# First loads as fewer, longer rows, with context and key weights at the head of the queue, in a decoder layer on one core

## The diff under test

The host lays the inputs out so that each load writes a whole row per partition: `wq`, `up_w`, `down_w`, `fc2_w`, `expert_w` with the row index first; the context, the two cross-attention weights `xwk_t` and `xwq_t`, and gamma and beta already repeated; `fc1` and the gate in one array, the two weights of `vout` in one, and the output bias and gain inside the table `tab`. Loads that were two or four become one or two: `wq` comes in halves, not quarters. The queue asks first for the context and the key weights, then for `xt` and `wq`. The table WHEN is new for every engine; in the first pair `keys` 0 and 1 and `keys_turn` 0 now stand ahead of `project_in`, and on ScalarE the splits of the context and of `xwk` come ahead of those of `xt` and `wq`. The arithmetic of each operation is as before.

```diff
     "pe": {
-        "project_in": [[91, 106], ...
-        "k_turn": [[121], ...
-        "keys": [[134, 164, 188, 214, 240, 266, 293, 326], ...
-        "keys_turn": [[169, 192, 218, 259, 272, 314, 331, 352], ...
-        "fold": [[335, 357, 455, 536, 592, 661]],
+        "keys": [[67, 91, 124, 165, 190, 238, 286, 324], ...
+        "keys_turn": [[95, 129, 186, 207, 247, 282, 339, 370], ...
+        "project_in": [[109, 133], ...
+        "k_turn": [[148], ...
+        "fold": [[265, 303, 496, 548, 579, 661]],
...
     "act": {
-        "x_high": [[31], ...
-        "split_wq": [[42, 53, 64, 75]],
-        "c_high": [[96], ...
-        "split_xw": [[107, 481]],
-        "key_exp": [[148, 178, ...
+        "c_high": [[36], ...
+        "split_xw": [[45, 125]],
+        "x_high": [[52], ...
+        "split_wq": [[69, 74, 87, 93]],
+        "key_exp": [[80, 114, ...
...
             def load_c(p):
                 cs_l.wait(sp, p, 0)
-                for twice in range(2):
-                    sp.dma_start(c2[twice * SEQ:(twice + 1) * SEQ], ctx[p].rearrange("(b c) n -> c b n", b=2))\
-                        .then_inc(c_load.sem, 16)
+                sp.dma_start(c2[:], ctx[p]).then_inc(c_load.sem, 16)
...
+            load_c(0)
+            sp.dma_start(ek[:, 1, :], xwk_t).then_inc(ld_xwk, 16)
             load_xt(0)
-            for k in range(KC):
-                sp.dma_start(wq_sb[:, k, :], wq[k * P:(k + 1) * P, :]).then_inc(ld_wq[k], 16)
-            load_c(0)
-            for twice in range(2):
-                sp.dma_start(ek[twice * XD:(twice + 1) * XD, 1, :], xwk_t).then_inc(ld_xwk, 16)
+            for h in range(2):
+                ks = slice(h * KC // 2, (h + 1) * KC // 2)
+                sp.dma_start(wq_sb[:, ks, :], wq[:, ks, :]).then_inc(ld_wq[h], 16)
             sp.dma_start(tab[:], tables).then_inc(ld_tab, 16)
...
-            sp.dma_start(bout[:], xb_out.partition_broadcast(P)).then_inc(ld_xb, 16)
-            for b in range(2):
-                sp.dma_start(bcol[b * SEQ:(b + 1) * SEQ, :], xb_out.rearrange("(o n) -> o n", n=1)).then_inc(ld_xb, 16)
-                sp.dma_start(gcol[b * SEQ:(b + 1) * SEQ, :], xg.rearrange("a c n -> (a c) n")).then_inc(ld_xb, 16)
+            sp.dma_start(eqt[0:XD, 1].rearrange("p k n t -> p (k n t)"), xw_vo).then_inc(ld_xwv, 16)
+            sp.dma_start(mt[:].rearrange("p k b o -> p (k b o)"), xwq_t).then_inc(ld_xwq, 16)
             load_ct(0)
...
-            for k in range(KC):
-                sp.dma_start(up_sb[:, k, :], up_w[k * P:(k + 1) * P, :]).then_inc(ld_up[k], 16)
-            sp.dma_start(gate_sb, gate_w.rearrange("(k p) n -> p k n", p=P)).then_inc(ld_gate, 16)
-            sp.dma_start(fc1_sb, fc1_t.rearrange("(l p) k -> p l k", p=P)).then_inc(ld_fc1, 16)
-            sp.dma_start(expert_sb, expert_w.rearrange("(l p) m -> p l m", p=P)).then_inc(ld_fc1, 16)
-            sp.dma_start(gamma[:], ln_gamma.partition_broadcast(P)).then_inc(ld_gb, 16)
-            sp.dma_start(beta[:], ln_beta.partition_broadcast(P)).then_inc(ld_gb, 16)
+            for h in range(2):
+                ks = slice(h * KC // 2, (h + 1) * KC // 2)
+                sp.dma_start(up_sb[:, ks, :], up_w[:, ks, :]).then_inc(ld_up[h], 16)
+            sp.dma_start(fc1_gate_sb, fc1_gate).then_inc(ld_fc1, 16)
+            sp.dma_start(expert_sb, expert_w).then_inc(ld_expert, 16)
+            sp.dma_start(gb[:], gamma_beta).then_inc(ld_gb, 16)
...
             def split_wq(k):
-                act.wait_ge(ld_wq[k], 16)
+                act.wait_ge(ld_wq[k // 2], 16)
                 copy(wq_hi[:, k], wq_sb[:, k, :]).then_inc(hi_a, 1)
...
-        "ctx": ctx, "ctx_t": ctx.reshape(PAIRS, P, KC, P).transpose(0, 3, 2, 1),
-        "wq": _np.concatenate([v["attn_Wkv"], v["attn_Wq"]], 1),
+        "ctx": _np.tile(ctx.reshape(PAIRS, 2, SEQ, DM).transpose(0, 2, 1, 3), (1, 2, 1, 1)),
+        "ctx_t": ctx.reshape(PAIRS, P, KC, P).transpose(0, 3, 2, 1),
+        "wq": rows_first(_np.concatenate([v["attn_Wkv"], v["attn_Wq"]], 1), KC),
```

More of the change, by code:

```diff
@@ L39 @@
     "sp": {
[L40 to L45, removed]
+        "load_ct": [[0], [690], [1134], [1554], [2394], [2666], [3221], [3765]],
@@ L46 @@
+        "load_xt": [[1], [118], [337], [680], [1339], [1784], [2389], [2634]],
+        "late_loads": [[108, 1124]],
+        "load_x": [[109], [113], [1129], [1516], [2054], [2629], [3184], [3770]],
+        "load_c": [[110], [123], [685], [1139], [1789], [1869], [2639], [3189]],
+        "store": [[2007], [2644], [3195], [3594], [4186], [4441], [4632], [4799]],
     },
     "pe": {
-        "project_in": [[91, 106], [482, 501], [842, 857], [1395, 1415], [1954, 1978], [2462, 2481], [3011,
-            3031], [3550, 3570]],
@@ L84 @@
[L84 to L95, removed]
+        "keys": [[67, 91, 124, 165, 190, 238, 286, 324], [365, 392, 438, 487, 514, 565, 600, 634], [759, 807,
[3 rows of a table added]
@@ new lines @@
+        "keys_turn": [[95, 129, 186, 207, 247, 282, 339, 370], [434, 458, 478, 523, 570, 596, 630, 811], [956,
[3 rows of a table added]
+        "project_in": [[109, 133], [443, 462], [816, 835], [1377, 1396], [1902, 1921], [2413, 2433], [2972,
+            2992], [3518, 3538]],
+        "k_turn": [[148], [477], [851], [1421], [1963], [2448], [3012], [3558]],
+        "q_turn": [[155], [492], [858], [1442], [1984], [2466], [3052], [3580]],
+        "scores": [[170, 213], [527, 614], [880, 939], [1486, 1582], [2002, 2092], [2524, 2598], [3078, 3153],
+            [3611, 3712]],
@@ new lines @@
+        "vout": [[196]],
+        "prob_turn": [[234, 261, 298, 320], [657, 678, 711, 735], [1154, 1168, 1235, 1256], [1618, 1682, 1776,
+            1798], [2137, 2170, 2283, 2296], [2716, 2754, 2813, 2859], [3228, 3244, 3404, 3418], [3836, 3868,
+            3920, 3966]],
+        "fold": [[265, 303, 496, 548, 579, 661]],
+        "values": [[293, 333], [705, 749], [1229, 1271], [1757, 1817], [2199, 2315], [2773, 2878], [3263, 3437],
+            [3899, 4004]],
+        "project": [[348, 374], [763, 781], [1307, 1329], [1832, 1854], [2357, 2378], [2907, 2937], [3466,
+            3483], [4019, 4036]],
@@ new lines @@
+        "context": [[398], [984], [1517], [2055], [2630], [3184], [3728], [4207]],
+        "queries": [[483, 518, 574, 605, 648, 699, 740, 802], [871, 915, 960, 1020, 1080, 1113, 1158, 1303],
[3 rows of a table added]
+        "queries_turn": [[543, 610, 643, 694, 754, 798, 831, 876], [935, 1041, 1076, 1108, 1277, 1298, 1368,
[4 rows of a table added]
+        "combine": [[684], [1047], [1568], [2127], [2679], [3234], [3780], [4257]],
+        "attend": [[716, 896], [1210, 1423], [1738, 1965], [2333, 2540], [2883, 3094], [3443, 3627], [3874,
+            4116], [4344, 4439]],
@@ new lines @@
+        "o_turn": [[922], [1451], [1993], [2567], [3123], [3656], [4144], [4465]],
+        "o_return": [[970], [1502], [2040], [2614], [3170], [3708], [4192], [4512]],
+        "x2_turn": [[1032], [1553], [2112], [2665], [3248], [3794], [4252], [4551]],
+        "routing": [[1061, 1094], [1603, 1635], [2155, 2174], [2720, 2739], [3275, 3307], [3821, 3840], [4277,
+            4291], [4572, 4587]],
+        "hidden": [[1126, 1172], [1654, 1700], [2209, 2255], [2785, 2831], [3326, 3372], [3924, 3970], [4306,
+            4376], [4601, 4629]],
@@ L96 @@
+        "hidden_turn": [[1204, 1261], [1732, 1802], [2287, 2305], [2868, 2964], [3413, 3422], [3961, 4058],
+            [4363, 4430], [4657, 4666]],
+        "shared": [[1239, 1281, 1351, 1460], [1781, 1880, 1941, 2023], [2449, 2471, 2497, 2576], [3013, 3030,
+            3056, 3131], [3563, 3585, 3660, 3686], [4071, 4093, 4149, 4175], [4408, 4470, 4487, 4517], [4671,
+            4688, 4705, 4723]],
     },
     "dve": {
-        "split_wq": [[48, 60, 71, 82]],
-        "values_by_pair": [[108], [499], [859], [1415], [1971], [2482], [3029], [3571]],
@@ L112 @@
[L112 to L118, removed]
@@ L126 @@
-        "fold": [[519, 646, 782, 894]],
-        "query_max": [[535, 568, 620, 658, 709, 744, 804, 844], [926, 957, 981, 1018, 1125, 1203, 1249, 1302],
[3 rows of a table removed]
-        "query_sub": [[542, 576, 639, 670, 724, 758, 811, 851], [933, 965, 988, 1069, 1178, 1210, 1271, 1328],
[3 rows of a table removed]
-        "query_sum": [[556, 607, 664, 690, 750, 798, 825, 877], [951, 1035, 1084, 1131, 1216, 1255, 1308, 1344],
[3 rows of a table removed]
-        "query_rec": [[582, 619, 676, 708, 757, 810, 850, 893], [963, 1042, 1091, 1177, 1223, 1277, 1315, 1356],
[3 rows of a table removed]
-        "key_scale": [[730], [1231], [1675], [2286], [2783], [3410], [3908], [4304]],
@@ new lines @@
+        "split_wq": [[79, 86, 94, 100]],
+        "values_by_pair": [[126], [460], [835], [1394], [1919], [2432], [2992], [3538]],
+        "score_max": [[186, 192, 230, 262], [545, 557, 655, 661], [897, 903, 1111, 1139], [1533, 1543, 1652,
+            1677], [2038, 2053, 2118, 2151], [2545, 2551, 2647, 2659], [3099, 3105, 3211, 3225], [3628, 3634,
```

(157 more changed lines are left out.)

142 lines of the change are left out of this document (26 added, 116 removed), and 90 rows, old and new, of the table WHEN.

## What the kernel has to compute

```python
x = layernorm(x + attn(x, Wq, Wkv, Wo))             # 32 heads of 16, one shared key/value head, causal, ALiBi bias
x = layernorm(x + xattn(x, ctx_4096, Wq, Wkv, Wout, b_out, g))
x = layernorm(x + ffn(x, ...))

def xattn(x, context, Wq, Wkv, Wout, b_out, g):     # the 64 tokens are the channels, the 512 features the positions
    q = einsum('oc,bcn->bon', Wq, x)
    k, v = split(einsum('oc,bcn->bon', Wkv, context), 2, axis=1)
    q = softmax(split_heads(q), axis=-2) * scale    # 8 heads of 64, over a head's channels
    k = softmax(split_heads(k), axis=-1)            # over the 512 positions
    ctx = einsum('bhdn,bhen->bhde', k, v)
    out = einsum('bhde,bhdn->bhen', ctx, q)
    out = einsum('oc,bcn->bon', Wout, out.reshape(b, h * e, n)) + b_out
    return norm_over_channels(out) * g

def ffn(x, ...):                                    # 8 experts, top 2
    routing_weights, _ = top_k(x @ gate_w, 2)
    shared = (relu(x @ up_w) ** 2) @ down_w
    routed = ((x @ fc1_w @ expert_w) * sum(routing_weights)) @ fc2_w
    return layernorm(shared + routed) * gamma + beta
```

## The kernel as it stood

| | before |
|---|---|
| median of 3 runs | 506.47 us (505.64 to 507.59) |
| profiled execution | 504.69 us |
| its span in the trace | 502.9 us |
| TensorE matmul busy | 464.4 us (92%) |
| VectorE / ScalarE / GpSimd busy | 370.9 / 283.0 / 173.2 us |
| DMA moved | 22.74 MB, mean 45 GB/s |

### One profiled run, no edit

One profiled execution on the slowest core, in us unless ns is written; L12 is line 12 of the kernel. 1 busy time (PEld: TensorE's weight loads), 2 busy tenths in 40 slices (PEclk: granted clock), 3 DMA queues, 4 the chain that ended last, 5 costly groups with the idle time before them and its releaser, 6 DMA issues.

```text
span 502.9 us, 8312 instructions
## 1 busy us (share of the span) xinstructions
PE 464.4 (92%) x2960; PEld 310.7 (62%) x2960; DVE 370.9 (74%) x789; ACT 283.0 (56%) x563; POOL 173.2 (34%) x178
## 2 busy tenths in 40 slices
PE   2979999889999999999999999999999999999593
PEld 2544765647775775658675777558675775585371
DVE  3755899987578957599588958896688976875433
ACT  4575787657663765547654565547653665444020
POOL 1221145357434334224333433342242433423211
PEclk9999999999999999999999999999999999999787
DMA  8950201002702100020100400120000200000000
GB/s 231 358 178 7 80 1 42 2 2 57 216 2 61 46 1 1 0 83 4 42 1 22 104 2 2 42 64 1 1 2 0 65 1 1 23 1 6 17 21 21
DMA packets 12154, 22.74 MB, mean 45 GB/s; under 512 B 2129, under 2 KB 2513, under 8 KB 11985
## 3 DMA queue, kind: packets, MB, share of 16 engines
q1 hardware_dynamic: 12112, 22.21, 14.5%
HBM read 20.11 MB, written 2.10 MB: 44 GB/s over the span
## 4 chain that ended last, share of the span: by engine, by line
PE 78%; DVE 11%; ACT 5%; issue 3%; POOL 2%; DMA 1%; SPq 0%; POOLq 0%; ACTq 0%; DVEq 0%
PE bank L514 45%; PE bank L522 17%; PE bank L694 5%; PE bank L659 4%; PE bank L600 3%; PE bank L594 1%; PE bank L666 1%; PE bank L617 1%; DMA cw<-in_wq 1%; DVE x L955 1%; ACT ekt L1070 1%; DVE cs L802 1%; DVE eq L930 1%; ACT eqt L1070 1%; DVE norms L807 1%
## 5 line engine op out<-in xcount | busy, mean ns | idle before, releaser
L1336 POOL TENSOR_TENSOR eq<-eq,qrec 128x512 f32<-128x512 f32 x64 | 70.6, 1102 | 149.2 <-DVE qrec L939 149.1
L1070 ACT ACTIVATE ekt<-bank 128x512 f32<-128x512 f32 x64 | 38.2, 596 | 43.3 <-PE bank L659 21.6
L925 DVE TENSOR_REDUCE qmax<-bank 128x8 f32<-128x512 f32 x64 | 43.5, 679 | 23.4 <-PE bank L514 23.1
L514 PE MATMUL bank<-down_sb,cw 128*128 128x512 f32 x128 | 59.7, 594 | 0.0
L1070 ACT ACTIVATE eqt<-bank 128x512 f32<-128x512 f32 x64 | 38.2, 596 | 36.9 <-PE bank L522 33.6
L1173 ACT ACTIVATE ek<-bank,kneg 128x512 f32<-128x512 f32 x64 | 43.9, 686 | 26.2 <-DVE kneg L911 25.8
L911 DVE TENSOR_REDUCE kneg<-bank 128x1 f32<-128x512 f32 x64 | 43.6, 681 | 20.1 <-PE bank L514 19.7
L935 DVE TENSOR_REDUCE qsum<-eq 128x8 f32<-128x512 f32 x64 | 43.3, 676 | 13.2 <-ACT eq L1191 12.7
L930 DVE TENSOR_TENSOR eq<-bank,qmax 128x512 f32<-128x512 f32 x64 | 43.8, 684 | 11.4 <-PE bank L522 10.8
L1329 POOL TENSOR_TENSOR prob<-prob,srec 128x512 f32<-128x512 f32 x32 | 33.5, 1049 | 52.5 <-DVE srec L889 52.5
L1191 ACT ACTIVATE eq<-eq 128x512 f32<-128x512 f32 x64 | 40.1, 628 | 18.9 <-DVE eq L930 18.4
(11 more groups left out here) (132 smaller groups left out, 1072.6 us busy)
## 6 DMA issues: line engine op xcount, KB each, us to landing
c<-in_ctx SPq DMA_DIRECT2D x16, 256.0 KB, 5.0
xt_in<-in_xt SPq DMA_DIRECT2D x8, 256.0 KB, 2.5
ct<-in_ctx_t SPq DMA_DIRECT2D x8, 256.0 KB, 3.0
x<-in_x SPq DMA_DIRECT2D x8, 256.0 KB, 4.7
down_sb<-in_up_w SPq DMA_DIRECT2D x4, 512.0 KB, 8.5
down_sb<-in_down_w SPq DMA_DIRECT2D x1, 2048.0 KB, 10.7
out<-cw SPq DMA_DIRECT2D x8, 256.0 KB, 2.0
cw<-in_wq SPq DMA_DIRECT2D x4, 272.0 KB, 4.2
```

The lines of the kernel that those rows point to most:

```text
L514: ins = pe.matmul(o, l, r, start=start and j == 0, stop=stop and j == n - 1)
L925: dve.tensor_reduce(qmax[:, v, :], heads(BQ[:]), ALONG_FREE, ALU.max).then_inc(u_max.sem, 1)
L1070: return act.activation(o, i, ACT.Copy, scale=scale)
L1336: pool.tensor_tensor(w, w, qrec[:, v, :, None].broadcast_to([P, XH, XD]), ALU.mult)\
```

## Expected

TensorE was taken to bound the kernel, so its idle time counts: 0.3 lost in the opening, 2.4 back from 20 to 45 us, 1.2 from 60 to 120, about -3.3 us; 503.2 us predicted, range 500.0 to 506.5.

## Timing with the edit

The edit saved 0.77% of the run time.

The changed kernel takes 501.99 us (median of 6 runs, 501.45 to 503.31), against 505.99 (504.28 to 507.59) for the kernel before in the same runs: a ratio of 0.9923, 95% interval 0.9900 to 0.9945, or 4.0 us less. Its profiled execution took 501.94 us, with a span of 500.2 against 502.9.

What follows compares the result with a forecast made beforehand.

Steps and rivals of the forecast that it cites:

- one term too large: TensorE from 20 to 45 us: of 2.9 us lacking, 2.4 us expected back through keys ahead and folds in the gaps.
- one that gave nearly nothing: TensorE from 60 to 120 us: of 4.9 us lacking, the new order may take back about 1.2 us.
- one left out: Last stage: a dependent chain of unchanged operations, said to keep its length; no gain or loss in the sum.
- the fold weights land sooner: 20 to 45 us: fold products, their weights landing sooner, stand in the old gaps; part of the 2.4 us.
- The start of the opening: Up to project_in: keys 0 at about 7.6 us, project_in at 11.5 to 13; a loss of 0.3 us.
- The prediction's way to a slower result: ScalarE: key_exp 0 behind wq splits, project_in over 3 us later, about 509 us; slower given 0.10.
- Long rows: Opening loads: should quicken; at 348 GB/s project_in starts at about 11.5 us, a gain of 0.4 us.

## Looking back

### Why the prediction was right, and which of its terms were not

The forecast was 503.2 us, 3.3 us faster; measured were 501.99 and 4.0 us. The direction and the mechanism held: TensorE has its gaps filled in the opening. The sum was put together wrongly, with one term too large, one that gave nearly nothing, and one left out; that it came so near is in part luck.

**The main cause is the opening, and in it the filled gaps.** With the old opening put back under the new orders of everything behind it, the kernel took 505.29 us, a ratio to the kernel before of 0.9992 (0.9973 to 1.0011) against 0.9923: 3.5 of the 4.0 us are gone. With only the first two `fold` steps, which merge weights, moved behind the first pair's output projection it took 504.54 us, a ratio of 0.9965: 2.1 of the 4.0 us hang on them. They are 3.4 us of TensorE work that no softmax chain feeds, and in the changed kernel they run at 30.1 and 34.0 us, inside the gaps of the first pair's softmax chains. There they cost about 0.5 us: from the product of keys near 20 us to the output projection it takes 19.0 us with both folds and 18.5 with neither. In the kernel before they ran behind these gaps, at 36.2 and 38.4 us, where TensorE had no idle time. The prediction expected 2.4 us back from 20 to 45 us by folds and early keys together. The mechanism was right, the size was not: TensorE's idle time in this stretch fell by only 0.8 us (2.9 before, 2.1 after), because early keys without the folds leave it 4.7 us idle. Nor was it that the fold weights land sooner: in the kernel before they had landed by 27.6 us, ahead of the gaps that are filled now, and the run with the folds moved has the same loads as the changed kernel. It is the place in TensorE's order that counts.

**The start of the opening went as forecast in its times, not in its price.** The first product, `keys` 0, was expected at 7.6 us, and `project_in`, the first product of the attention, between 11.5 and 13; they came at 7.26 and 12.08. The prediction charged 0.3 us for it, as only about 2 us of key work would stand ahead of project_in. But TensorE idles 8.9 us up to project_in (7.26 + 1.66) against 9.9: the key work took the other 3.2 us. It ran slowly, though (last section), so that 1 us is not all won. The prediction's way to a slower result was that `key_exp` 0, the softmax step behind keys 0, stands behind the wq splits in ScalarE's fixed order. In the profiled execution of the changed kernel this cost it about 0.1 us. In two other kernels with this opening and queue wq could be split only from 9.25 and 9.70 us on, and not from 8.22: key_exp 0, ready at 9.1 us, started at 10.36 and 10.81, TensorE waited 2.82 and 3.22 us for it and not 1.66, and project_in started at 13.46 and 14.32, later than forecast. So this risk is real in the opening, at 1.3 to 1.7 us; how often it strikes the changed kernel isn't known.

**Long rows gave nothing alone.** With the old orders they gave 505.65 us (ratio 0.9996, 0.9973 to 1.0018): wq landed 0.7 us sooner, but as a half with two quarters to split behind it. With the new orders, taking them away cost 1.1 us in the medians and 1.6 by the ratios (503.05 us, 0.9955, intervals that just overlap): the context was there at 5.71 us and not at 4.17, and the first product started 1.5 us later.

**Behind the opening the waits stayed, but the new orders are needed.** The prediction took 1.2 us from TensorE's waits between 60 and 120 us, in the second pair; idle time there fell from 4.9 to 4.7 us. Without the new opening the new orders behind it gave nothing that shows (505.29 us, above). But the new opening followed by the old orders took 503.66 us (0.9971, 0.9950 to 0.9991): 2.4 of the 4.0 us need the new orders behind it. One thing that is seen of them is that they keep the lead: with the same orders behind it, the new opening is 3.15 us ahead of the old one at the first pair's output stage and 3.24 at the last one's. What else in them pays isn't shown.

**The tail was left out.** That the last stage, a dependent chain of unchanged operations, keeps its length was the term that the prediction put at nothing and that failed in the traces. From the last pair's output stage to the end it takes 32.5 us in all four traces with the new orders there (the changed kernel, and it with short rows, with the old opening, and with the folds moved), and 34.0 in two of three with the old orders (32.7 in the third, where the opening is the new one). In the new order four independent matmuls are kept for the gap ahead of the last `x2_turn`, the transposes ahead of the routing products. TensorE stands for 1.46 us there and no longer for 3.19, and its granted clock falls to 0.50 after that step, not in it: the transposes take 0.66 us and not 1.12, the 48 products behind them 10.29 and not 11.33. The page "TensorE: Matmul & The Clock Gate" of the Trainium skill (section "What's actually happening") has the clock halved after idle time and names the same two levels; the trace of the kernel before agrees, 0.56 and then 0.50 in and behind a stretch without a matmul, while in the changed kernel the clock fell with products running. That the filled gap makes the whole 1.5 us isn't shown: the third trace with the old orders has the gap (3.18 us) and the slow transposes (1.12), and yet its 48 products took only 9.99 us. Put alone into the kernel before, the new tail gave 504.51 us, a ratio of 0.9978 (0.9954 to 1.0001), and in that trace this stage took 33.7 us, with products no faster than before (11.42 us). What the tail is worth in timed runs stays open.

Also open is why the parts add to less than the whole: new opening with old rest 0.9971, old opening with new rest 0.9992, both together 0.9923. The intervals are each 0.2% wide to either side.

### To carry over

When an opening is bound by loads, ask which product needs the fewest bytes, and put it first; but look at once at what its chain leaves idle behind it, and keep work that depends on no chain (here weight products) for those gaps. An operation that is ready should not stand, in a fixed order, behind one that waits for a load: here that cost from 0.1 to 1.7 us, as the load landed. A larger load that landed sooner was worth nothing here, where the step behind it had been fed by its smaller pieces. Look at the last gap too: in the traces the stage with four independent matmuls kept for it was up to 1.5 us shorter, though the timed runs don't settle what that is worth.

### What the runs showed of the hardware

The profile's granted clock reads 1.00 through the opening, but TensorE's first products run slowly. In the changed kernel, first and second half of the first project_in:

```profile
12.70 0.43 PE L509 MATMUL bank<-wq_hi,xt_lo 128*128 128x272 f32 x1
12.92 0.43 PE L509 MATMUL bank<-wq_hi,xt_hi 128*128 128x272 f32 x1
...
16.87 0.29 PE L509 MATMUL bank<-wq_hi,xt_lo 128*128 128x272 f32 x1
17.00 0.29 PE L509 MATMUL bank<-wq_hi,xt_hi 128*128 128x272 f32 x1
```

The same product starts every 0.22 to 0.23 us in the first half and every 0.12 to 0.13 in the second. The slow stretch runs from 7.26 to about 16.5 us, with the wait of 1.66 us inside; in the kernel before, which starts at 9.87 us with 24 products in a row, it ended at 12.75. "TensorE: Matmul & The Clock Gate" of the Trainium skill (section "Wait — 56ns, not 53.3ns?") gives a start-to-start time of columns divided by 1.2 GHz for a cold array, by which 227 ns are the estimate for these 272 columns; the trace agrees, with 0.22 to 0.23 us, against a granted clock that reads 1.00. The twelve products of the first half cost about 12 x 0.10 = 1.2 us more than those of the second, an estimate from the two rates of the trace. That a busier start would win it back was not tried.

The landing of the same loads also varies: with the new queue order the first half of wq could be split from 8.22, 9.25 or 9.70 us on in three profiled executions.
